# Routed expert rows added into the output by accumulating scatters, shared experts all ahead of the routed ones

### What does this kernel compute?

```python
x = x + xattn(ctx, ctx, layernorm(x), Wk, Wv, bv, Wq, bq, Wo, bo)   # x: 64 x 128 x 128, ctx: 64 x 77 x 128

def geglu(x, w1, w2, w3):
    return gelu(x @ w1) * (x @ w2) @ w3
xf = layernorm(x).reshape(-1, 128)            # 8192 tokens
shared = geglu(xf, w1s, w2s, w3s)             # 128x512, 128x512, 512x128
idx = argmax(xf @ Wg, axis=-1)                # 8 experts
final = zeros_like(xf)
for e in range(8):
    final = final + where((idx == e)[:, None], geglu(xf, W1[e], W2[e], W3[e]), 0.0)
x = x + (shared + final).reshape(64, 128, 128)
```

### What does the change do?

The output tensor gets extra dummy rows behind the tokens. Each group's base is stored to the output by a plain DMA as soon as it is complete, and the routed rows are added there by indirect DMAs with an accumulate. List rows hold the normalized token and its number only (129 words in place of 257), so a group is listed two steps after it is loaded and not four. Padding rows point at dummy rows of the output, each at one of its own, where before they pointed out of bounds and were skipped. All shared experts run before the routed stage, the last group's among them, woven into the table's computation; the read-back, the addition and the second store at the end are gone. The tiles of 128 rows stand first in each four, where they stood last.

```diff
-ROW = 2 * D + 1
+ROW = D + 1
+SPARES = 2 * SPARE_PAIRS + SINGLES
+PADS = E + SPARES
+DUMMIES = PADS * P
+IN_LOOP = NG - 4
...
 def is_single(t):
-    return t.slot % PERIOD == PERIOD - 1 or isinstance(t.n, int) and t.n == TILES - 1
+    return t.slot % PERIOD == 0
...
+            def store_base(g):
+                sp.wait_ge(T.acc_ready, g + 1)
+                sp.dma_start(out_v[:, group(g), :], res[:, group(g), :]
+                             ).then_inc(T.base_stored if g < IN_LOOP else T.late_stored, 16)
+
             for i in range(NG):
...
+                if 0 <= i - 4 < IN_LOOP:
+                    store_base(i - 4)
...
-            sp.wait_ge(T.tiles_ready, 2)
+            sp.wait_ge(T.tiles_ready, 1)
             for k in range(RING):
                 load_tile(tile(0, k), first=k == 0)
+            for g in range(IN_LOOP, NG):
+                store_base(g)
...
-            sp.dma_start(y_part[:, cut:].rearrange("p (b d) -> p b d", d=D), out_v[:, last, :]).then_inc(T.y_read, 16)
-            sp.wait_ge(T.y_read, 16)
-            sp.dma_start(y_part[:, 0:cut].rearrange("p (b d) -> p b d", d=D), out_v[:, first, :]).then_inc(T.y_read, 16)
-            sp.wait_ge(T.y_based, 2)
-            sp.dma_start(out_v[:, first, :], y_part[:, 0:cut].rearrange("p (b d) -> p b d", d=D)
-                         ).then_inc(T.y_stored, 16)
...
                         nc.gpsimd.indirect_dma_start(
-                            out_rows, bass.IndirectOffsetOnAxis(ap=row_in[t.slot][:, j, 2 * D:ROW].bitcast(I32), axis=0),
-                            row_out[t.slot][:, j * D:(j + 1) * D], None, bounds_check=TOK - 1, oob_is_err=False
-                        ).then_inc(scattered[t.slot], 16)
-
+                            out, bass.IndirectOffsetOnAxis(ap=row_in[t.slot][:, j, D:ROW].bitcast(I32), axis=0),
+                            row_out[t.slot][:, j * D:(j + 1) * D], None, bounds_check=TOK + DUMMIES - 1,
+                            oob_is_err=True, compute_op=ALU.add).then_inc(scattered[t.slot], 16)
+
+            pool.wait_ge(T.base_stored, IN_LOOP * 16)
+            pool.wait_ge(T.late_stored, (NG - IN_LOOP) * 16)
+            pool.wait_ge(T.dummies_zero, 16)
             run_routed(pool, slot)
...
             def accumulate(g):
                 dve.wait_ge(T.down_ps, g + 1)
-                into = res[:, group(g), :] if is_late(g) else staged(g)[:, :, 0:D]
-                nc.vector.tensor_tensor(into, res[:, group(g), :], b4(bank[1][:, :]), ALU.add).then_inc(T.acc_ready, 1)
+                nc.vector.tensor_tensor(res[:, group(g), :], res[:, group(g), :], b4(bank[1][:, :]), ALU.add).then_inc(T.acc_ready, 1)
...
-                nc.vector.tensor_tensor(row_out[t.slot][:, j * D:(j + 1) * D], row_in[t.slot][:, j, 0:D],
-                                        bank[5 + j][:, 0:D], ALU.add).then_inc(T.r_out, 2 if is_single(t) else 1)
+                nc.vector.tensor_copy(row_out[t.slot][:, j * D:(j + 1) * D], bank[5 + j][:, 0:D]
+                                      ).then_inc(T.r_out, 2 if is_single(t) else 1)
...
             up(NK * (NG - 2) + 2)
             up(NK * (NG - 2) + 3)
+            up(NK * (NG - 1))
+            down(NG - 2, 0)
+            up(NK * (NG - 1) + 1)
+            down(NG - 2, 1)
+            up(NK * (NG - 1) + 2)
...
-            down(NG - 2, 0)
+            up(NK * (NG - 1) + 3)
             pe.wait_ge(T.lo_ready, NG)
             fetch_T(tile(0, 0))
-            down(NG - 2, 1)
+            down(end, 0)
+            down(end, 1)
             run_routed(pe, slot)
-
-            for k in range(NK):
-                up(NK * end + k)
```

More of the change, by code:

```diff
@@ L26 @@
 TILES = PAIRS + SINGLES
-ROW = 2 * D + 1
+ROW = D + 1
 PAD_TILES = TOK // R + 1
-LIST_TILES = E * PAD_TILES + 1
+LIST_ROWS = E * PAD_TILES * R
 RING = 8
@@ L33 @@
 STAGES = 4
-LATE = 4
 EPS = 1e-5
@@ L41 @@
 T_BANKS = (7, 1)
-LAST_BANKS = (1, 5, 6, 7)
-NOWHERE = 4 * TOK
+SPARE_PAIRS = 2
+SPARES = 2 * SPARE_PAIRS + SINGLES
+PADS = E + SPARES
+DUMMIES = PADS * P
+IN_LOOP = NG - 4
 QUOTA = (0,) * 2 + (4,) * 10 + (3,) * 4
@@ L55, in is_single @@
 def is_single(t):
-    return t.slot % PERIOD == PERIOD - 1 or isinstance(t.n, int) and t.n == TILES - 1
-def entry(t):
-    return ENTRIES - 1 if isinstance(t.n, int) and t.n == TILES - 1 else t.n
+    return t.slot % PERIOD == 0
 def landed(slot, laps):
-    return (16 if slot % PERIOD == PERIOD - 1 else 32) * laps
+    return (16 if slot % PERIOD == 0 else 32) * laps
 def later_than(s, k):
@@ L78, in halves @@
     return range(first, first + HALVES[i])
-def is_late(g):
-    return g >= NG - LATE
 def xattn_moe(nc, x, ctx_t, keys_in, values_in, w1s, w2s, w3s, W1, W2, W3, out):
     x_v = x.rearrange("b p d -> p b d")
-    out_v = out.rearrange("b p d -> p b d")
-    out_rows = out.rearrange("b p d -> (b p) d")
-    rows = nc.dram_tensor("token_rows", (LIST_TILES * R, ROW), F32).ap()
+    out_v = out[0:TOK, :].rearrange("(b p) d -> p b d", p=P)
+    rows = nc.dram_tensor("token_rows", (LIST_ROWS + SPARES * P, ROW), F32).ap()
     with ExitStack() as stack:
@@ L115, in xattn_moe @@
         numbers = sb("numbers", [P, B], I32)
-        padding = sb("padding", [P, ROW])
+        padding = sb("padding", [P, PADS * ROW])
         oh = [sb(f"oh{i}", [P, G, E], BF16) for i in range(2)]
@@ L196, in pair_entries @@
         def pair_entries(table):
-            return table[:, :].rearrange("p (c s) -> p c s", s=PERIOD)[:, 0:PAIRS // (PERIOD - 1), 0:PERIOD - 1]
+            return table[:, :].rearrange("p (c s) -> p c s", s=PERIOD)[:, 0:PAIRS // (PERIOD - 1), 1:PERIOD]
         def single_entries(table):
-            return table[:, :].rearrange("p (c s) -> p c s", s=PERIOD)[:, :, PERIOD - 1]
+            return table[:, :].rearrange("p (c s) -> p c s", s=PERIOD)[:, :, 0]
         spent = res[:, :, :].rearrange("p b d -> p (b d)")
@@ L205, in xattn_moe @@
                   for i in range(RING)]
-        y_part = spent[:, 0:LATE * G * D]
         out_at = 2 * F + RING * 2 * ROW
@@ L209, in xattn_moe @@
         single_out = [spent[:, out_at + i * D:out_at + (i + 1) * D] for i in range(RING // PERIOD)]
-        row_out = [single_out[i // PERIOD] if i % PERIOD == PERIOD - 1 else pair_out[i - i // PERIOD]
+        row_out = [single_out[i // PERIOD] if i % PERIOD == 0 else pair_out[i - 1 - i // PERIOD]
                    for i in range(RING)]
@@ L227, in xattn_moe @@
         n2_ready n2T_ps hi_ready lo_ready gate_ps up_ps gelu_done inner_ready down_ps acc_ready
-        id_staged zero_acc lists_full pads_ready tiles_ready padded
+        id_staged lists_full pads_ready tiles_ready padded
         xT_ps x_hi x_ready s_turn_ps w12_copied w3_copied r_up_ps r_gelu r_inner r_down_ps r_out
-        y_read y_based last_down last_out y_stored
+        base_stored late_stored dummies_zero padding_ready spares_padded
         act_passed dve_passed pool_passed""".split()
@@ L266, in after_single @@
         def after_single(t):
-            return t.slot % PERIOD == 0
+            return t.slot % PERIOD == 1
         def single_no(t):
-            return SINGLES - 1 if t.slot % PERIOD != PERIOD - 1 else t.lap * (RING // PERIOD) + t.slot // PERIOD
+            return t.lap * (RING // PERIOD) + t.slot // PERIOD
         first = RING + 2
@@ L321, in _ @@
                     load_half(n)
+                if 0 <= i - 4 < IN_LOOP:
+                    store_base(i - 4)
             sp.dma_start(w3[:, 0:E * NK * D].rearrange("p (s d) -> p s d", d=D),
                          W3.rearrange("e (k p) d -> p (e k) d", p=P)).then_inc(T.w3_loaded, 16)
[L325 to L329, removed]
+            pads = padding[:, :].rearrange("p (q c) -> p q c", c=ROW)
+            sp.wait_ge(T.padding_ready, 2)
+            sp.dma_start(out[TOK:TOK + DUMMIES, :].rearrange("(q p) d -> p q d", p=P), pads[:, :, 0:D]
+                         ).then_inc(T.dummies_zero, 16)
+            sp.dma_start(rows[LIST_ROWS:LIST_ROWS + SPARES * P, :].rearrange("(q p) c -> p q c", p=P), pads[:, E:PADS, :]
+                         ).then_inc(T.spares_padded, 16)
             sp.wait_ge(T.pads_ready, 1)
             for e in range(E):
-                pad(sp.value_load(pad_i[0:1, e:e + 1], min_val=0, max_val=(LIST_TILES - 1) * R))
+                row = sp.value_load(pad_i[0:1, e:e + 1], min_val=0, max_val=LIST_ROWS)
+                sp.dma_start(rows[bass.ds(row, P), :], pads[:, e, :]).then_inc(T.padded, 16)
             def load_tile(t, first=False):
-                row = sp.value_load(to[0:1, bass.ds(entry(t), 1)], min_val=0, max_val=(LIST_TILES - 1) * R)
+                end = LIST_ROWS + (SPARES - (1 if is_single(t) else 2)) * P
+                row = sp.value_load(to[0:1, bass.ds(t.n, 1)], min_val=0, max_val=end)
                 if first:
-                    sp.wait_ge(T.padded, (E + 2) * 16)
+                    sp.wait_ge(T.padded, E * 16)
+                    sp.wait_ge(T.spares_padded, 16)
                     for r in range(STAGES):
```

(132 more changed lines are left out.)

26 lines of the change are left out of this document (removed).

### What does the profiler show before the change?

How to read it: one execution, slowest core, us unless ns; L and a number is a source line. 1 busy time by engine, 2 the same in 40 slices (tenths; PEclk the granted TensorE clock), 3 DMA queues, 4 the chain that set the end, 5 groups by cost and what they waited for, 6 DMA issues and landing times. The chain is left out here.

```text
span 466.3 us, 10177 instructions
## 1 busy us (share of the span) xinstructions
PE 426.2 (91%) x3116; PEld 382.2 (82%) x3116; DVE 290.6 (62%) x818; ACT 265.4 (57%) x475; POOL 247.4 (53%) x388
## 2 busy tenths in 40 slices
PE   5587999999999999899797799999999999999982
PEld 5466888888888888788576789999999999999862
DVE  3457875676756677555668267667667667567632
ACT  2357565665656656565622267667667677677520
POOL 5975688776677778666761014434434433433410
PEclk9879999999999999999999799999999999999997
DMA  6222231233313332181213503233223223221015
GB/s 198 82 81 84 82 100 41 82 93 106 84 52 86 95 106 82 47 238 69 92 68 115 158 13 92 62 87 87 64 85 90 60 81 94 61 78 34 24 31 157
DMA packets 35963, 40.13 MB, mean 86 GB/s; under 512 B 4038, under 2 KB 29384, under 8 KB 35920
## 3 DMA queue, kind: packets, MB, share of 16 engines
q1 hardware_dynamic: 30144, 26.49, 20.5%
q0 software_dynamic: 5344, 12.63, 7.7%
q10 hardware_dynamic: 432, 0.48, 0.4%
HBM read 24.60 MB, written 15.44 MB: 86 GB/s over the span
## 5 line engine op out<-in xcount | busy, mean ns | idle before, releaser
L507 POOL DMA_INDIRECT y<-row_buf,res x61 | 59.3, 971 | 98.7 <-DVE row_buf L923 89.1
L604 ACT CAST w_t<-w 128x1024 fp32r x82 | 85.3, 1044 | 14.8 <-issue 5.8
L476 POOL DMA_INDIRECT token_rows<-stage,pos x64 | 64.1, 1001 | 25.9 <-issue 23.8
L1183 PE MATMUL bank<-xh,w_t 128*128 128x256 f32 x240 | 72.2, 301 | 1.1 <-DVE sg L904 1.1
L612 ACT ACTIVATE sge<-bank 128x512 f32<-128x512 f32 x71 | 42.4, 597 | 50.8 <-PE bank L1185 48.5
L754 DVE TENSOR_TENSOR sg<-sge,bank 128x512 f32<-128x512 f32 x64 | 43.6, 682 | 41.1 <-PE bank L1068 22.3
L1185 PE MATMUL bank<-xh,w_t 128*128 128x256 f32 x240 | 67.1, 280 | 0.0
L1184 PE MATMUL bank<-xl,w_t 128*128 128x256 f32 x240 | 67.1, 279 | 0.0
L1066 PE MATMUL bank<-parts_s,w 128*128 128x512 f32 x128 | 58.7, 459 | 8.3 <-ACT sge L551 7.6
L551 ACT ACTIVATE sge<-bank 128x512 f32<-128x512 f32 x64 | 38.4, 600 | 45.5 <-PE bank L1068 44.1
L904 DVE TENSOR_TENSOR sg<-sge,bank 128x512 f32<-128x512 f32 x60 | 41.1, 686 | 33.8 <-ACT sge L612 33.8
(11 more groups left out here) (182 smaller groups left out, 860.4 us busy)
## 6 DMA issues: line engine op xcount, KB each, us to landing
res<-token_rows SPq DMA_DIRECT2D x30, 257.0 KB, 2.9
res<-x SPq DMA_DIRECT2D x16, 256.0 KB, 4.0
raw<-L_ffn_W SPq DMA_DIRECT2D x16, 256.0 KB, 3.6
cxT<-ctx_t SPq DMA_DIRECT2D x16, 154.0 KB, 2.5
res<-token_rows SPq DMA_DIRECT2D x11, 128.5 KB
token_rows<-padding SPq DMA_DIRECT2D x10, 128.5 KB, 3.2
token_rows<-stage,pos POOLq DMA_INDIRECT x64, 2.9
y<-row_buf,res POOLq DMA_INDIRECT x61, 2.5
```

The costliest lines, as they stand in the source:

```text
L476: nc.gpsimd.indirect_dma_start(rows, bass.IndirectOffsetOnAxis(ap=pos[g % 4][:, j:j + 1], axis=0), stage[g % STAGES][:, j * ROW:(j + 1) * ...
L507: nc.gpsimd.indirect_dma_start(out_rows, bass.IndirectOffsetOnAxis(ap=row_in[t.slot][:, j, 2 * D:ROW].bitcast(I32), axis=0), row_out[t.slo ...
L604: nc.scalar.copy(w12_t[t.slot % 2][:, w * 2 * F:(w + 1) * 2 * F], w12[:, bass.ds(e * (4 * F) + w * 2 * F, 2 * F)].bitcast(F32)).then_inc(T ...
L1183: mm(dst, hi, xh[q][:, :], start=True, stop=False)
```

### How fast was the old version?

| what | value |
|---|---|
| time, median of 3 runs | 467.94 us (467.12 to 470.66) |
| the profiled execution | 468.1 us |
| its span | 466.3 us |
| granted TensorE clock, mean | 0.971 |
| TensorE (PE) busy | 426.2 us (91%) |
| VectorE (DVE) busy | 290.6 us (62%) |
| ScalarE (ACT) busy | 265.4 us (57%) |
| GpSimd (POOL) busy | 247.4 us (53%) |
| DMA traffic | 40.13 MB, of it 15.44 MB written to HBM |

### Did it help?

The edit cost 1.2% of the run time.

The changed kernel takes 475.43 us (median of 4 runs, 473.81 to 475.69) against 468.0 us (median of 4 runs), a ratio of 1.0121 (95% interval 1.0089 to 1.0154). The changed kernel is slower by 1.2%; the forecast was 455.2 us, 2.7% less than before.

A forecast was written before the change was run, and what follows sets the result against it. The prediction took TensorE, busy without a gap in the routed stage, and the tail behind it as the bound. It summed 467.9 - 15.7 (tail) + 2 (routed stage's delay) + 1 (accumulate) = 455.2 us, range 450.5 to 462.5.

The forecast's parts named there:

- List rows of half the size and base stores: Smaller list rows and base stores, under a DMA share of 0.26 in the routed stage: claimed to move nothing.
- has room for most of: Transition before the routed stage: absorbs most of the last group's moved shared work, about 9 us, with 7 us won back.
- net delay of 2 us: Start of the routed stage: delayed 2 us net by the moved shared work and the later first tile load.
- the late table: Transition: tile table finished between more shared steps, first tile load later, part of the gap may stay; within the 2 us.
- The tail: After the last routed scatter: two output reads, an addition and last stores, 15.7 us on the path, all removed.
- 1 us for the accumulate: End of the kernel: the last scatter must also read and add, costing 1 us.
- The rival in the prediction: Routed stage: accumulating scatters at 3 us each, 71 taking 213 us instead of 180, about 487 us; chance of slower 0.10.

### Why was the prediction wrong?

**The main cause of the slowdown is the order of GpSimd's work in the attention stage.** In the traces the shorter tail saves 11.3 us and the transition with the start of the routed stage costs 11.0 us; these nearly cancel, and the attention stage, 6.4 us longer, is what is left. With the base gone from the list rows, a group is listed two steps earlier, and its four list scatters then stand in front of the rstd that GpSimd owes VectorE. At group 1, where the kernel before had nothing to list, rstd came at 42.29 and not 38.51, and the normalization on VectorE and the transpose on TensorE waited. With the rstd chain alone put back in front of the scatters the kernel took 470.73 us, a ratio of 1.0015 to the kernel before in place of 1.0121: 1.06 of the 1.21%, or 5.0 us. Part of it, some 0.9 us at group 11, is a fill of padding rows on GpSimd that ran beside the normalization and was moved off it by the same edit.

The prediction put the attention stage at nothing: "List rows of half the size and base stores, under a DMA share of 0.26 in the stage, move nothing." It looked at bytes and at a DMA share, and that share was of the routed stage; it did not ask which queue got new work ahead of what.

**The step that missed by most is the reckoning that the transition "has room for most of" the last group's shared expert**, 9 us of work with 7 us won back and a net delay of 2 us. The transition and the start of the routed stage grew by 11.0 us (7.7 and 3.3). With the last group's shared expert left out the kernel took 467.08 us, 8.3 us less, so that work cost nearly its full length. The idle time of 4.06 us in the trace before was not spare room. It was TensorE waiting for a gelu that ScalarE held behind the tile table (complete at 254.50) and two weight copies:

```profile
255.45 1.99 ACT L604 CAST w_t<-w 128x1024 fp32r x2 [4.72 <-DVEq L888]
257.35 0.59 ACT L551 ACTIVATE sge<-bank 128x512 f32<-128x512 f32 x1
```

The changed kernel keeps that order: again 2.98 us idle, and behind it the clock at 0.50 from 270 to 280, so that 32 down products took 6.35 us. The table also moved. Woven between four more shared steps, it was complete 32.1 us after the transpose of group 14 (268.31 less 236.20) in place of 24.3 us (254.50 less 230.16), 7.8 us later, and in both kernels the first routed product comes 12.5 us after it. With the last gelus ahead of the wait for the table (and the last inner product and the first tile's transpose moved to match) the kernel took 469.84 us, 5.6 us less, and that distance was 6.9 us. The forecast named the late table and gave it part of 2 us; it did not count the dependent steps between it and the first product. This edit alone also brings the kernel level with the one before (1.0002), but the gap that it closes was in the kernel before as well, where the list scatters' delay is new.

Of the 3.3 us at the start of the routed stage, 1.4 are a wait for VectorE of 2.48 us at 285.32 where the kernel before had 1.07 at 271.58. From 287.5 to 290 the granted clock was 0.50 again, where before it was 1.00 from 273 to 277. Whether it comes from the tile of 128 rows now standing first was not run.

**The tail had the right mechanism and the wrong size.** The prediction took 15.7 us off for the read-back, the addition and the second store, and added 1 us for the accumulate. These steps are gone, but the tail from the last routed product is 8.05 us in place of 19.37: 11.3 us less, not 14.7. The accumulate is not what was missed: with plain writes the kernel took 475.62 us, the same, and its tail was 9.4 us. From the last product to the last bytes it takes some 4 us (463.95 to before 468), much as the last scatter of before did (446.93 to 450.60). But the span goes on to 472.0, 4 us in which no engine is busy and nothing moves; with plain writes it was 6 us (last bytes before 469, end at 474.9). What this time is the traces do not show, and it stays open.

**That moved work was free where it stood** was not seen either. Before, the last group's up steps and down products ran from 447 to 457 while the output was being read back, a transfer that landed at 459.04. Taking away the transfer and the work beside it saves the longer of the two, once; the work then has to be paid in full elsewhere.

**The rival in the prediction, an accumulating scatter slower than the 2.4 us at which the stage asks for one, did not come about.** GpSimd took 1.556 us for each and TensorE stayed busy for 50.00 of 50 us in the middle of the stage.

The misses add up: 6.1 us ahead of the transition, 9.0 in it and behind it (11.0 less 2), 3.4 in the tail, 18.5 us together, against a span of 472.0 where the forecast amounts to 453.6 (455.2 less the 1.6 us by which the span of before lies under its time).

With both orders and the padding fill mended the kernel took 465.62 us, 0.9901 (0.9871 to 0.9931) of the kernel before: the idea is worth about 1%, not the 2.7% of the forecast. In its trace the tail is 8.11 us in place of 19.37, but from group 0's transpose to that of group 15 it takes 221.47 us in place of 216.50, and the routed stage 182.86 in place of 179.89: that much of the cost stays on the path.

### What carries over to other kernels?

When a change drops a dependence, see where the freed work now stands in its engine's order, and what another engine waits for behind it; an engine that is half idle on average (GpSimd at 53%) can still be late at single groups. Idle time in a trace is room for other work only if its cause goes or the new work can be issued inside it: name what the engine waits for and whether the new work stands ahead of or behind that wait. Work that ran beside a transfer is not saved with the transfer, and it has to be priced again where it lands.

### What did the runs show of the hardware?

- The accumulate of an indirect scatter of 128 rows of 512 bytes costs GpSimd 1.556 us in place of 0.974, and the landing is 3.3 in place of 2.2 us. Its packets are 12272 against 4320 on the queue, for the same 8.89 MB, and none of it showed in the time of a stage that issues one each 2.4 us (ratio 1.0121 with the accumulate, 1.0114 without).
- VectorE's normalization of four 128x128 blocks takes 1.11 us alone and 2.55 us where it ran beside GpSimd's cast and subtraction of a 128x512 block (2.52 us at 54.02 in the kernel before, beside the same pair); beside a GpSimd fill of 128x2967 (2.56 us from 189.77) it took 1.95 us. The Trainium skill's page "SBUF — State Buffer", section "Who interferes with whom", says that a `tensor_scalar` in a two-port mode contends with GpSimd for a shared pair of ports. The trace agrees in kind: the two overlaps cost 1.44 and 0.84 us over the 1.11 us alone. No row shows in which mode the instruction ran.
- After 2.98 us of idle time TensorE was granted 0.50 of its clock for the ten microseconds from 270, the 1.2 GHz level, although it was busy for 8.48 of them; with the idle time cut to 1.08 us the same stretch had 1.00. The product rows show it too: 6.35 us for 32 down products, 3.97 us at full clock.
- With an indirect scatter as its last transfer this kernel ended 8.05 us after the last tensor product (9.4 us with plain writes), though the last bytes moved about 4 us before the end (6 us with plain writes).
